# A depthwise convolution's opening: the outer transform's load behind the images' first two loads, the weights' loads dealt out over four written-out parts

## The chip, the cores and the metric

One core of a Trainium2 chip runs the whole program. The metric is device time in microseconds (us), the median of several executions; it does not contain the host's work.

## The reference

Two layers act on 32 images of 96 channels and 56 x 56 pixels, all in float32 outside the quantised products. Layer 0 is a depthwise 7 x 7 convolution with bias, a layer norm over the channels, a two-layer perceptron with exact GELU, a scale per channel and a residual. Layer 1 takes each image as 3136 tokens, applies a Fourier transform over the tokens between two products and two batch norms, then a quantised perceptron, each with a residual. The change touches the convolution alone:

```
h = jax.lax.conv_general_dilated(x, conv_w, window_strides=(1, 1), padding=((3, 3), (3, 3)),
        dimension_numbers=('NCHW', 'OIHW', 'NCHW'), feature_group_count=dim)
h = h + conv_b[None, :, None, None]
...
```

## The kernel before

The program has two phases. `conv_phase` convolves all 32 images and writes the result to `h_dram` in DRAM; `image_phase` then runs everything else, image by image. Between them stand short blocks that fold the batch norms into the weights (GpSimd, called POOL, and VectorE, called DVE) and set constant rows.

`conv_phase` works in 24 parts of 4 channels. For part n:

- SyncE (SP) issues four loads of x into `xpad` (`load_x`, L257; 32 partitions of 12,544 B each). `load_x(n)` waits until POOL has copied part n - 2 out of that buffer.
- POOL copies the padded pixels into `xblk` (`to_blocks`, L299), in two copies.
- TensorE (PE) transposes `xblk` into PSUM (`turn_bank`, L382, 30 transposes a part); ScalarE (ACT) moves each of the eight banks to `xt` (`move_out`, L343).
- ACT issues four loads of the filters' rows from DRAM into `wt` (`load_filters`, L322; 128 pieces of 1,536 B each, 192 KB a load) and lays them out as Toeplitz matrices (`lay_out`, L334, eight copies).
- PE multiplies (L401, 24 matmuls of 448 columns, in eight groups of three), DVE adds the bias and writes `h` (L438), SP stores `h` (`store`, L262, 112 partitions of 14,336 B).

The work of part n + 1 on ACT and the transposes of part n + 1 on PE are interleaved with the matmuls of part n. Each engine runs its own instruction list in order: `parts` (L243) makes a loop of 11 turns with two parts each, and writes out the last two. In a part SP issues `load_x(n + 2)`, waits until DVE has finished part n (L282), and issues the store of n. So the load of x for part n + 3 follows the store of part n.

DMAs that SP issues go through one hardware queue (q1 in the trace), those of ACT through another (q10), each in order on every one of the 16 DMA engines.

Ahead of the parts stands an opening:

- The filters go through DRAM. SP loads the 7 x 7 taps, DVE spreads them into shifted rows (L414, L419), ACT stores these rows in DRAM with four DMAs (L349, 96 pieces of 3,024 B each), waits until all are there, and only then issues `load_filters(0)` (L322).
- SP issues `load_x(0)`, then the load of `transform` (L272, the outer Fourier transform, 112 partitions of 12,768 B), then `load_x(1)`, and then all 54 loads of the weights (L275) one after the other. Only behind these comes the loop, whose first action is `load_x(2)`.
- `transform` lies in `h`, slot 1, which part 1 will write. DVE deals its columns out to `outer_dft` (L427, L430) ahead of the loop.

Two of the 54 loads fill the odd and the even rows of `outer_inv`: 57 partitions of 12,544 B each. The others are small, many of them single columns. Nothing waits for the weights until the folds behind the last part (POOL and DVE).

Of the kernel before, what the change touches and what calls it, by code (L numbers as in the profile page):

```python
# [17 lines left out]
PT = 112  # L18
# [4 lines left out]
K1 = PT // 2 + 1  # L23
NS = (K1 + 1) // 2
# [6 lines left out]
NPART = C // CC  # L31
# [8 lines left out]
FROW = 9  # L40
WINDOW = 2 * BIN - 1
FIRST_X = BX - 4
SLOTS_T = 4
FOLD_STEPS = 11
LN0_EPS, LN_EPS, BN_EPS = 1e-5, 1e-5, 1e-5
# [122 lines left out]
def hybrid_layers(nc: bass.Bass, x, filters, conv_b, ln_g, ln_b, w1, b1, w2, b2, layer_scale,  # L168
                  aw1, bn1, r, i_, rb, ib, aw2, bn2, fw1, fb1, fw2, fb2,
                  ident_c, fa_c, fb_c, ib_c, ia_c, out):  # L170
    NB = x.shape[0]
    h_dram = nc.dram_tensor("h_tokens", (NPART, PT, NB * NQ * CC), F32, kind="Internal").ap()
    t1_dram = nc.dram_tensor("residual_stream", (NB, C, NTOK), F32, kind="Internal").ap()
    g_dram = nc.dram_tensor("outer_spectrum", (NQ, ROWS, H2), F32, kind="Internal").ap()
    v_dram = nc.dram_tensor("inner_inverse", (NS, PT, C), F32, kind="Internal").ap()
    f_dram = nc.dram_tensor("row_filters", (BR, C, WINDOW * TAPS), F32, kind="Internal").ap()
    x_img = x.rearrange("b c h w -> b c (h w)")
    out_img = out.rearrange("b c h w -> b c (h w)")
    with ExitStack() as ctx:
        wts = Weights(ctx, nc)  # L180
        with ExitStack() as staging:
            raw = RawWeights(staging, nc)
            loads = weight_loads(wts, raw, ln_g, ln_b, w1, b1, w2, b2, layer_scale, aw1, bn1, r, i_, rb, ib, aw2,
                                 bn2, fw1, fb1, fw2, fb2, ident_c, fa_c, fb_c, ib_c, ia_c)
            conv_phase(nc, x_img, filters, f_dram, conv_b, ident_c, fa_c, h_dram, wts, raw, loads)
        image_phase(nc, x_img, h_dram, t1_dram, g_dram, v_dram, wts, out_img)


def conv_phase(nc, x_img, filters, f_dram, conv_b, ident_c, fa_c, h_dram, wts, raw, loads):
    NB = x_img.shape[0]  # L190
    NTB = -(-(NYB + 1) // SLOTS_T)
    NT = 2 * NTB
    NSUM = 2 * CC
    with ExitStack() as ctx:
# [16 lines left out]
        transform = h[:, 1, :, :, :, :].rearrange("p b y e c -> p (b y e c)")[:, 7 * FROW:7 * FROW + NQ * 2 * K1]  # L211

        consts_loaded = ctx.enter_context(nc.semaphore("c_consts_loaded"))
        weights_loaded = ctx.enter_context(nc.semaphore("c_weights_loaded"))
# [4 lines left out]
        passed = ctx.enter_context(nc.semaphore("c_passed"))  # L219
        taps_loaded = ctx.enter_context(nc.semaphore("c_taps_loaded"))  # L220
        transform_loaded = ctx.enter_context(nc.semaphore("c_transform_loaded"))
        rows_zeroed = ctx.enter_context(nc.semaphore("c_rows_zeroed"))
        rows_made = ctx.enter_context(nc.semaphore("c_rows_made"))
        rows_stored = ctx.enter_context(nc.semaphore("c_rows_stored"))
# [15 lines left out]
        def channels(n, c=0, count=CC):  # L240
            return bass.ds(n * CC + c, count)

        def parts(eng, part):  # L243

            with eng.Fori(0, NPART // 2 - 1) as g:
                part(g * 2, g, 0, True, True)
                part(g * 2 + 1, g, 1, True, True)
            part(NPART - 2, NPART // 2 - 1, 0, True, False)
            part(NPART - 1, NPART // 2 - 1, 1, False, False)

        @block.sync
        def _(sp):
            def load_x(n, slot):

                sp.wait_ge(blocked.sem, blocked.at(n - 2))
                for c in range(CC):
                    sp.dma_start(xpad[c * NB:(c + 1) * NB, slot, TOP:TOP + SIDE, :].rearrange("b y x -> b (y x)"),  # L257
                                 x_img[:, channels(n, c, 1), :].rearrange("b o t -> (b o) t")
                                 ).then_inc(x_loaded[slot].sem, 16)

            def store(n, slot):
                sp.dma_start(h_dram[bass.ds(n, 1), :, :].rearrange("o p f -> (o p) f"),  # L262
                             h[:, slot, :, :, :, :].rearrange("p b y e c -> p (b y e c)")
                             ).then_inc(h_stored[slot].sem, 16)

            sp.dma_start(spare[:, 1, 0:7 * FROW], filters[:, (SIDE - 4) * FROW:(SIDE + 3) * FROW]
                         ).then_inc(taps_loaded, 16)
            sp.dma_start(ident[:, :], ident_c).then_inc(consts_loaded, 16)
            sp.dma_start(bias[:, :], bass.AP(conv_b.tensor, 0, [[0, PT], [1, C]])).then_inc(consts_loaded, 16)
            sp.wait_ge(pads_zeroed, 3)  # L270
            load_x(0, 0)
            sp.dma_start(transform, fa_c.rearrange("p q m -> p (q m)")).then_inc(transform_loaded, 16)  # L272
            load_x(1, 1)
            for dst, src in loads:
                sp.dma_start(dst, src, allow_slow_non_contiguous=True).then_inc(weights_loaded, 16)  # L275

            def part(n, g, slot, has_next, has_second):
                if has_second:
                    load_x(n + 2, slot)

                sp.wait_ge(h_ready.sem, h_ready.at(n))
                sp.sem_inc(passed, 1)  # L282
                store(n, slot)

            parts(sp, part)
            sp.wait_ge(weights_loaded, 16 * len(loads))
            for slot in range(2):
                sp.wait_ge(h_stored[slot].sem, h_stored[slot].at(NPART // 2 - 1))
# [29 lines left out]
        def _(act):  # L318
# [18 lines left out]
            def move_out(n, slot, k):  # L337

                half, j = k // NTB, k % NTB
                w = min(SLOTS_T, NYB + 1 - SLOTS_T * j)  # L340

                act.wait_ge(turned.sem, turned.at(n, k))
                nc.scalar.copy(xt[:, slot, :, half, :, SLOTS_T * j:SLOTS_T * j + w],  # L343
                               psum[0:KB, k % 4, 0:w * NB * CC].rearrange("p (s c b) -> p c b s", b=NB, c=CC)
# [14 lines left out]
            def part(n, g, slot, has_next, has_second):  # L359
                if has_next:  # L360
                    load_filters(n + 1, 1 - slot)
                    for c in range(CC):
                        for k in range(NT * c // CC, NT * (c + 1) // CC):
                            move_out(n + 1, 1 - slot, k)
                        lay_out(n + 1, g + slot, 1 - slot, c)

            parts(act, part)

        @block.tensor
        def _(pe):  # L370
            def turn_bank(n, slot, k):
# [7 lines left out]
                width = NB * CC  # L379
                for s in range(min(SLOTS_T, NYB + 1 - SLOTS_T * j)):  # L380
                    at = KB * (SLOTS_T * j + s)
                    last = pe.transpose(psum[0:KB, k % 4, s * width:(s + 1) * width],  # L382
# [29 lines left out]
        @block.vector  # L412
        def _(dve):
            nc.vector.memset(spare[:, 0, 0:BR * WINDOW * TAPS], 0.0).then_inc(rows_zeroed, 1)  # L414
            dve.wait_ge(rows_zeroed, 1)
            dve.wait_ge(taps_loaded, 16)
            for row in range(BR):
                at = SIDE - 4 - FIRST_X
                nc.vector.tensor_copy(row_filters[:, row, at:at + 7, BR - 1 - row:BR + 6 - row], taps7[:, :, 1:8]  # L419
                                      ).then_inc(rows_made, 1)  # L420
            dve.wait_ge(consts_loaded, 32)
            dve.wait_ge(transform_loaded, 16)
            columns = transform.rearrange("p (q m) -> p q m", m=2 * K1)
            for j in range(2):
                for part_ in range(2):
                    at, count = NS * (2 * j + part_), NS - j
                    nc.vector.tensor_copy(wts.outer_dft[0:PT, :, at:at + count],  # L427
                                          columns[:, :, K1 * part_ + j:K1 * (part_ + 1):2])
                    if j:
                        nc.vector.memset(wts.outer_dft[0:PT, :, at + count:at + NS], 0.0)  # L430

            def part(n, g, slot, has_next, has_second):
                dve.wait_ge(h_stored[slot].sem, h_stored[slot].at(g - 1))
                for k in range(NSUM):
                    c, half = k // 2, k % 2

                    dve.wait_ge(summed.sem, summed.at(n, k))
                    nc.vector.tensor_scalar(  # L438
                        h[:, slot, :, :, half, c],
                        psum[0:PT, 4 + k % 4, 0:NB * NYB].rearrange("p (b y) -> p b y", b=NB),  # L440
                        bias[:, channels(n, c, 1)], None, ALU.add).then_inc(h_ready.sem, 1)

            parts(dve, part)
            dve.wait_ge(weights_loaded, 16 * len(loads))
            fold_weights(nc, dve, wts, raw, batch_norms, dve_done)

# [926 lines left out]
```

## Time and profile before

| | us |
|---|---|
| three executions | 4280.88, 4281.11, 4283.36 |
| their median | 4281.11 |
| profiled execution: span from the first to the last instruction | 4284.2 |
| first matmul of part 0 | at 51.97 |
| last convolution matmuls begin | at 608.5 |

No time of the profiled execution is listed beside its span, so the span stands for it. PE is busy 3901.8 us of the span (91%), DVE 2888.6 (67%), ACT 2482.4 (58%), POOL 1798.8 (42%). Busy shares are averages over both phases; what the opening costs is read from timelines of its first 200 us, engine by engine. In them a line gives the start, the time until the end of the merged instructions, engine and source line, what is written from what, the count, and in brackets how long the engine was idle before, and who released it. Engine names with a q (SPq, ACTq) are the sequencers that issue DMAs: their time is that of issuing, not of the transfer.

### The profile page before, as it was taken

How to read it: one execution, taken by the hardware profiler on the slowest of the kernel's cores; microseconds unless marked ns; L12 is line 12 of the kernel's file. 1: busy time of each engine (PE TensorE's matmuls, PEld its weight loads, DVE VectorE, ACT ScalarE, POOL GpSimd, SP SyncE). 2: the span in 40 equal slices, each digit the busy share in tenths (PEclk: the TensorE clock that was granted, in tenths of full speed). 3: DMA queues.
4: the chain of work that ended last, by engine and by line, in shares of the span. 5: the costliest groups of instructions: out<-in, count | busy, mean ns of one | idle time of the engine just before them, and what ended most of it. 6: DMA issues, size and time to landing. Idle time of an engine off the chain costs nothing.

```text
span 4284.2 us, 82719 instructions
## 1 busy us (share of the span) xinstructions
PE 3901.8 (91%) x21010; PEld 2783.0 (65%) x21010; DVE 2888.6 (67%) x9311; ACT 2482.4 (58%) x5250; POOL 1798.8 (42%) x2437
## 2 busy tenths in 40 slices
PE   5999986899999999999999999999999999999985
PEld 2444444677777777777777777777777777777764
DVE  2333333477777777777777777777777777777765
ACT  2333422466666666666666666666666666666654
POOL 1111153444444444444444444444444444444421
PEclk8999997899999999999999999999999999999986
DMA  6656543444444444444444444444444444444431
GB/s 151 176 160 179 157 127 77 117 112 125 121 120 123 124 123 122 122 124 123 125 126 123 122 126 123 125 126 126 125 126 123 125 126 126 126 125 126 113 97 53
DMA packets 402345, 535.27 MB, mean 125 GB/s; under 512 B 218553, under 2 KB 378793, under 8 KB 382761
## 3 DMA queue, kind: packets, MB, share of 16 engines
q1 hardware_dynamic: 387852, 513.23, 44.5%
q10 hardware_dynamic: 14272, 20.04, 1.9%
q14 instruction: 198, 1.62, 0.1%
q8 instruction: 23, 0.38, 0.0%
HBM read 296.64 MB, written 236.50 MB: 124 GB/s over the span
## 4 chain that ended last, share of the span: by engine, by line
PE 70%; POOL 4%; issue 2%; DVE 2%; ACT 2%; DMA 1%; POOLq 0%; SPq 0%; DVEq 0%; ACTq 0%
PE psum L1013 12%; PE psum L1019 11%; PE psum L1053 7%; PE psum L1041 7%; PE psum L1033 5%; PE psum L1082 4%; POOL h_norm L724 4%; PE psum L1064 4%; PE psum L1075 3%; PE psum L1110 3%; PE psum L1103 2%; PE psum L1062 2%; PE psum L1063 2%; PE psum L1095 2%; PE psum L1025 2%
## 5 line engine op out<-in xcount | busy, mean ns | idle before, releaser
L707 POOL TENSOR_TENSOR scales<-sums,minus_half 112x4 f32<-112x4 f32 (+1 forms) x480 | 648.9, 1354 | 1090.9 <-DVE sums L874 1088.5
L753 POOL TENSOR_TENSOR both<-plus,minus 128x224 f32<-128x224 f32 (+2 forms) x768 | 504.4, 679 | 759.5 <-DVE minus L932 384.6
L1013 PE MATMUL psum<-hn,w_sb 96*128 96x448 f32 x1344 | 580.4, 570 | 1.6 <-ACT hn L774 1.6
L1019 PE MATMUL psum<-hid,w_sb 128*96 128x448 f32 x1344 | 548.7, 544 | 13.7 <-ACT hid L789 13.5
L789 ACT ACTIVATE hid<-psum,b_sb 128x448 f32<-128x448 f32 x672 | 412.6, 636 | 216.5 <-PE psum L1013 183.0
L401 PE MATMUL c_psum<-c_xt,c_toeplitz 128*112 128x448 f32 x1152 | 479.3, 554 | 47.2 <-ACT c_xt L343 22.7
L807 ACT ACTIVATE uw<-psum,spec 128x224 f32<-128x224 f32 (+2 forms) x768 | 359.5, 521 | 250.0 <-PE psum L1053 249.9
L724 POOL TENSOR_SCALAR h_norm<-h,sums,scales 112x96 f32<-112x96 f32 x896 | 454.2, 521 | 76.9 <-PE psum L1006 67.9
L438 DVE TENSOR_SCALAR c_h<-c_psum,c_bias 112x448 f32<-112x448 f32 x192 | 198.9, 1036 | 407.6 <-PE c_psum L401 407.6
L829 ACT ACTIVATE xn<-t_rows,offsets,scales 112x96 f32<-112x96 f32 x896 | 344.4, 458 | 102.1 <-POOL offsets L741 102.1
L1053 PEld LDWEIGHTS psum<-inner_dft,inner 112*128 112x128 f32 x2816 | 362.3, 193 | 61.4 <-issue 38.5
L916 DVE SCALAR_TENSOR_TENSOR act<-psum,scales,below 112x192 f32<-112x192 f32 x896 | 310.5, 408 | 133.8 <-PE psum L1033 119.9
L1013 PEld LDWEIGHTS psum<-hn,w_sb 96*128 96x128 f32 x1344 | 264.9, 205 | 205.6 <-issue 180.2
L1053 PE MATMUL psum<-inner_dft,inner 112*128 112x112 f32 x2816 | 379.0, 276 | 7.5 <-DVE minus L932 4.5
L932 DVE SCALAR_TENSOR_TENSOR plus<-psum,spec,uw 128x224 f32<-128x224 f32 (+2 forms) x768 | 326.2, 425 | 65.7 <-ACT uw L807 62.3
L1019 PEld LDWEIGHTS psum<-hid,w_sb 128*96 128x96 f32 x1344 | 207.3, 164 | 217.9 <-issue 196.2
L1041 PE MATMUL psum<-act,outer_dft 113*116 113x192 f32 x1792 | 336.4, 331 | 12.6 <-DVE act L916 12.6
L1033 PE MATMUL psum<-aw_sb,t 96*112 96x192 f32 x1792 | 332.8, 328 | 2.8 <-DVE t L894 2.8
L401 PEld LDWEIGHTS c_psum<-c_xt,c_toeplitz 128*112 128x112 f32 x1152 | 195.0, 181 | 214.3 <-issue 202.0
L845 ACT CAST h<-psum 128x448 f16<-128x448 f32 x672 | 312.2, 537 | 28.3 <-PE psum L1103 25.7
L932 DVE SCALAR_TENSOR_TENSOR minus<-psum,spec,uw 128x224 f32<-128x224 f32 (+2 forms) x768 | 323.9, 422 | 0.0
L894 DVE SCALAR_TENSOR_TENSOR t<-psum,b_sb,x_sb 96x448 f32<-96x448 f32 x224 | 228.9, 1022 | 121.0 <-PE psum L1019 93.5
(97 smaller groups left out, 7047.3 us busy)
## 6 DMA issues: line engine op xcount, KB each, us to landing
outer_spectrum<-outer SPq DMA_DIRECT2D x224, 336.0 KB
inner<-outer_spectrum SPq DMA_DIRECT2D x32, 1764.0 KB, 11.5
c_xpad<-x SPq DMA_DIRECT2D x96, 392.0 KB, 11.2
h_tokens<-c_h SPq DMA_DIRECT2D x24, 1568.0 KB, 8.4
h<-h_tokens SPq DMA_DIRECT2D x32, 1176.0 KB, 18.2
x_sb<-x SPq DMA_DIRECT2D x32, 1176.0 KB, 7.5
residual_stream<-t SPq DMA_DIRECT2D x224, 168.0 KB, 2.0
inner_inverse<-unmixed SPq DMA_DIRECT2D x224, 168.0 KB, 2.8
```

Of the source, the lines that this page charges most:

```text
L401: last = pe.matmul(psum[0:PT, 4 + k % 4, 0:NB * NYB], toeplitz[:, c, half, BR * d:BR * (d + 1), :].rearrange("p t x -> p (t x)"), xt[:, sl ...
L707: nc.gpsimd.tensor_tensor(scales[which][:, at:at + w], su[:, :, 5], minus_half[:, 0:w], ALU.pow).then_inc(ready.sem, 1)
L724: last = nc.gpsimd.tensor_scalar(h_norm[:, c % 3, j, :].rearrange("p (k c) -> p k c", c=CC), h[:, :, q, :], sums[0][:, q, 3:4], scales[0][ ...
L753: last = nc.gpsimd.tensor_tensor(both[:, g % 2, kind, 0:w, k * PT // 2:(k + 1) * PT // 2], half(plus), half(minus), ALU.subtract if k else ...
L789: nc.scalar.activation(hid[:, c % 2, m, :], bank("M1", c, m, CW, 128), ACT.Gelu, bias=b1_sb[:, m:m + 1]).then_inc(gelu_done.sem, 1)
L807: last = nc.scalar.activation(uw[:, c % 2, k, 0:w * PT // 2].rearrange("p (s k) -> p s k", s=w), re, ACT.Identity, bias=spec[:, kind, shif ...
L932: last = nc.vector.scalar_tensor_tensor(out=dst[:, c % 2, k, 0:w * PT // 2].rearrange("p (s k) -> p s k", s=w), in0=im, scalar=spec[:, kin ...
L1013: pe.matmul(bank("M1", c, m, CW, 128), w1_sb[:, m * 128:(m + 1) * 128], hn[:, c * CW:(c + 1) * CW], start=True, stop=True).then_inc(m1_mad ...
L1019: last = pe.matmul(dst, w2_sb[:, m, :], hid[:, c % 2, m, :], start=(m == 0), stop=(m == KF - 1))
L1033: last = pe.matmul(dst[:, j * H2:(j + 1) * H2], t1[:, c % 4, at:at + PT], aw1_sb[:, :], start=True, stop=True)
L1041: last = pe.matmul(dst[:, j * H2:(j + 1) * H2], outer_dft[:, CH * c + 2 * m + j, :], act1[:, (2 * c + m) % 4, j, :], start=True, stop=True)
L1053: last = pe.matmul(dst[:, u * PT:(u + 1) * PT], inner[:, at:at + 128], inner_dft[:, :], start=True, stop=True)
```

## The change

- `parts` writes out the first four parts and loops over the nine pairs behind them; the last two stay written out. Behind each of the first four it calls a function `between`.
- SP's opening is now `load_x(0)`, `load_x(1)`, `transform`, and no weights. SP's `between(n)` is `load_weights(n)`: every fourth load of the list from the n-th on, so 14, 14, 13 and 13 loads behind the stores of parts 0 to 3.
- DVE's `between(0)` is the dealing out of `transform`, now behind part 0. It ends with a wait for its own four copies, since part 1 writes over `transform`.

```
+EARLY = 4
...
-        def parts(eng, part):
-
-            with eng.Fori(0, NPART // 2 - 1) as g:
+        def parts(eng, part, between=lambda n: None):
+
+            for n in range(EARLY):
+                part(n, n // 2, n % 2, True, True)
+                between(n)
+            with eng.Fori(EARLY // 2, NPART // 2 - 1) as g:
...
             load_x(0, 0)
+            load_x(1, 1)
             sp.dma_start(transform, fa_c.rearrange("p q m -> p (q m)")).then_inc(transform_loaded, 16)
-            load_x(1, 1)
-            for dst, src in loads:
-                sp.dma_start(dst, src, allow_slow_non_contiguous=True).then_inc(weights_loaded, 16)
...
-            parts(sp, part)
+            def load_weights(n):
+                for dst, src in loads[n::EARLY]:
+                    sp.dma_start(dst, src, allow_slow_non_contiguous=True).then_inc(weights_loaded, 16)
+
+            parts(sp, part, load_weights)
...
-            dve.wait_ge(transform_loaded, 16)
...
+            def keep_transform(n):
+                if n:
+                    return
+                dve.wait_ge(transform_loaded, 16)
...
+                                              ).then_inc(transform_kept, 1)
...
+                dve.wait_ge(transform_kept, 4)
...
-            parts(dve, part)
+            parts(dve, part, keep_transform)
```

SP's list at the opening, before (`c_xpad` is the buffer of x, `c_h` with `outer_dft_c` the transform):

```order
L257 DMA c_xpad<-x 32x3136 x4
L272 DMA c_h<-outer_dft_c 112x3192
L257 DMA c_xpad<-x 32x3136 x4
L275 DMA ident<-identity 128x128
L275 DMA inner_inv<-inner_inv_c 112x112
L275 DMA outer_inv<-outer_inv_c 57x3136 x2
L275 DMA outer_inv<-outer_inv_c 1x3136
L275 DMA ln_gb<-ln_g 96x1
```

and now (`h_tokens<-c_h` is the store of part 0):

```order
L262 DMA c_xpad<-x 32x3136 x8
L278 DMA c_h<-outer_dft_c 112x3192
L262 DMA c_xpad<-x 32x3136 x4
L267 DMA h_tokens<-c_h 112x3584
L290 DMA ident<-identity 128x128
L290 DMA outer_inv<-outer_inv_c 1x3136
```

The x of parts 0, 1 and 2 and the transform come first; the weights begin behind the store of part 0.

SP's list of now at part 2, from the load of x for part 4 on:

```order
L262 DMA c_xpad<-x 32x3136 x4
L267 DMA h_tokens<-c_h 112x3584
L290 DMA outer_inv<-outer_inv_c 57x3136
L290 DMA ln_gb<-ln_b 96x1
L290 DMA scale_column<-layer_scale 96x1
L290 DMA fw_f<-fw 128x3x96
L290 DMA bn_row<-bn_mean 112x192
```

One of the two loads with 57 partitions now stands between the store of part 2 and the x of part 5, which follows nine more small loads; the other stands in the same place behind part 3.

DVE's list at the opening, before:

```order
L414 MEMSET c_h 96x3024
L419 COPY c_h<-c_h 96x7x7 x4
L427 COPY outer_dft<-c_h 112x28x29 x2
L427 COPY outer_dft<-c_h 112x28x28
L430 MEMSET outer_dft 112x28
```

and now:

```order
L421 MEMSET c_h 96x3024
L426 COPY c_h<-c_h 96x7x7 x4
L451 TENSOR_SCALAR c_h<-c_psum,c_bias 112x448 x8
L438 COPY outer_dft<-c_h 112x28x29 x2
L438 COPY outer_dft<-c_h 112x28x28
```

The eight additions of part 0 now stand ahead of the transform's copies.

## Rows read from the trace of the kernel before

**Rows 1.** The page, first line: the profiled execution's span.

```profile
span 4284.2 us, 82719 instructions
```

**Rows 2.** Timeline of PE, opening and first parts: start us, duration us, instructions, [idle before].

```profile
51.97 4.82 PE L401 MATMUL c_psum<-c_xt,c_toeplitz 128*112 128x448 f32 x6 [17.73 <-ACT c_toeplitz L334]
...
59.86 0.60 PE L382 MATMUL c_psum<-c_ident,c_xblk 128*128 128x128 f32 x4
60.30 2.42 PE L401 MATMUL c_psum<-c_xt,c_toeplitz 128*112 128x448 f32 x6
...
77.15 2.48 PE L401 MATMUL c_psum<-c_xt,c_toeplitz 128*112 128x448 f32 x6 [0.76 <-DVE c_h L438]
85.62 1.11 PE L382 MATMUL c_psum<-c_ident,c_xblk 128*128 128x128 f32 x4 [5.98 <-POOL c_xblk L299]
86.52 3.40 PE L401 MATMUL c_psum<-c_xt,c_toeplitz 128*112 128x448 f32 x6
...
107.03 2.50 PE L401 MATMUL c_psum<-c_xt,c_toeplitz 128*112 128x448 f32 x6 [0.74 <-DVE c_h L438]
...
131.58 3.54 PE L401 MATMUL c_psum<-c_xt,c_toeplitz 128*112 128x448 f32 x6 [1.91 <-ACT c_xt L343]
...
155.56 2.50 PE L401 MATMUL c_psum<-c_xt,c_toeplitz 128*112 128x448 f32 x6 [0.75 <-DVE c_h L438]
...
204.05 2.50 PE L401 MATMUL c_psum<-c_xt,c_toeplitz 128*112 128x448 f32 x6 [0.74 <-DVE c_h L438]
```

**Rows 3.** Timeline of ACT and its DMA issues (ACTq), same columns.

```profile
27.18 1.80 ACTq L322 DMA_DIRECT2D c_wt<-row_filters  x4
...
33.87 0.97 ACT L343 COPY c_xt<-c_psum 128x512 f32<-128x512 f32 x2 [0.27 <-PE c_psum L382]
50.39 0.77 ACT L334 COPY c_toeplitz<-c_wt 128x336 f32<-128x336 f32 x1 [15.55 <-DMA c_wt<-row_filters]
...
124.41 1.48 ACT L334 COPY c_toeplitz<-c_wt 128x336 f32<-128x336 f32 x2 [11.12 <-DMA c_wt<-row_filters]
...
146.89 1.50 ACT L334 COPY c_toeplitz<-c_wt 128x336 f32<-128x336 f32 x2 [7.38 <-DMA c_wt<-row_filters]
```

**Rows 4.** Timeline of SP's DMA issues, opening and two later parts.

```profile
8.64 7.45 SPq L275 DMA_DIRECT2D outer_inv<-outer_inv_c  x3
...
41.62 4.18 SPq L275 DMA_DIRECT2D scale_row<-layer_scale  x1
...
71.77 1.88 SPq L257 DMA_DIRECT2D c_xpad<-x  x4
...
130.64 0.34 SPq L262 DMA_DIRECT2D h_tokens<-c_h  x1
```

**Rows 5.** DMA queues from 15 to 20 us: packets, MB, share of 16 engines.

```profile
q1 hardware_dynamic: 130, 1.24, 74.9%
q10 hardware_dynamic: 133, 0.35, 27.6%
```

**Rows 6.** DMA queue of SP from 34 to 46 us, same columns.

```profile
q1 hardware_dynamic: 344, 0.91, 19.5%
```

**Rows 7.** Timeline of POOL: the copies for parts 0, 2, 5 and 23.

```profile
13.87 3.51 POOL L299 COPY c_xblk<-c_xpad 128x1920 f32<-128x1920 f32 x2 [10.57 <-DMA c_xpad<-x]
...
81.97 3.52 POOL L299 COPY c_xblk<-c_xpad 128x1920 f32<-128x1920 f32 x2 [51.78 <-DMA c_xpad<-x]
...
147.25 3.52 POOL L299 COPY c_xblk<-c_xpad 128x1920 f32<-128x1920 f32 x2 [19.38 <-DMA c_xpad<-x]
...
577.98 3.52 POOL L299 COPY c_xblk<-c_xpad 128x1920 f32<-128x1920 f32 x2 [19.21 <-PE c_psum L382]
```

**Rows 8.** Timeline of DVE: the transform's copies, and the fold behind the convolution.

```profile
19.23 2.04 DVE L427 COPY outer_dft<-c_h 112x812 f32<-112x812 f32 x4 [13.78 <-DMA c_h<-outer_dft_c]
...
632.87 0.35 DVE L1297 SCALAR_TENSOR_TENSOR aw_sb<-aw_sb,scale 96x192 f32<-96x192 f32 x1 [3.65 <-POOL scale L1273]
```

**Rows 9.** Windows of 10 us: busy time of the engines, granted clock (PEclk), DMA share, GB/s.

```profile
40.00:50.00 10.00, 0.00 (x0) 0.00 (x0) 0.00 (x0) 0.00 (x0) 0.00 (x0) 0.50 0.37 115
```

More of the change, by code:

```diff
@@ L221, in conv_phase @@
         transform_loaded = ctx.enter_context(nc.semaphore("c_transform_loaded"))
+        transform_kept = ctx.enter_context(nc.semaphore("c_transform_kept"))
         rows_zeroed = ctx.enter_context(nc.semaphore("c_rows_zeroed"))
@@ L421, in _ @@
             dve.wait_ge(consts_loaded, 32)
-            dve.wait_ge(transform_loaded, 16)
[L423 to L430, printed above, removed]
+            def keep_transform(n):
+                if n:
+                    return
+                dve.wait_ge(transform_loaded, 16)
+                columns = transform.rearrange("p (q m) -> p q m", m=2 * K1)
+                for j in range(2):
+                    for part_ in range(2):
+                        at, count = NS * (2 * j + part_), NS - j
+                        nc.vector.tensor_copy(wts.outer_dft[0:PT, :, at:at + count],
+                                              columns[:, :, K1 * part_ + j:K1 * (part_ + 1):2]
+                                              ).then_inc(transform_kept, 1)
+                        if j:
+                            nc.vector.memset(wts.outer_dft[0:PT, :, at + count:at + NS], 0.0)
+                dve.wait_ge(transform_kept, 4)
             def part(n, g, slot, has_next, has_second):
```

## The prediction

> **What bounds the kernel now.** The profile's own time is its span, 4284.2 us [rows 1], 3.1 above the median of the runs, 4281.1; I sum against the span and carry the difference over. A measurement of this kernel can tell about 0.2%, 8.6 us, from no change.
>
> I read the timeline of PE first. Its first matmul stands at 51.97 us, after 17.73 us of idle time that ACT's layout of the filters ended [rows 2]. In ACT's timeline that layout begins at 50.39, released by the load of the filter rows; everything else of ACT's was done at 34.84 (33.87 + 0.97). That load was issued at 27.18, when the rows were in DRAM, so it took 23.2 us [rows 3]. The DMA queues say why. From 34 to 46 us SP's queue keeps only 19.5% of 16 engines busy, 3.1 engines, and moves 0.91 MB [rows 6]: these are the two 57-partition loads of the outer inverse, which run on three engines. Where both queues have work they take turns packet by packet: 130 packets of q1 against 133 of q10 from 15 to 20 us [rows 5]. The filter rows need 36 packets on each engine (four loads of 128 pieces, 8 pieces and an end mark per engine each), so on those three engines they stand behind up to 36 large ones.
>
> A second hole follows: in part 1 PE is idle for 5.98 us, until POOL has copied the x of part 2 [rows 2], which came at 81.97 [rows 7] because SP could issue it only at 71.77, behind all weights [rows 4].
>
> From then on a part takes about 24.2 us ((204.05 - 107.03) / 4 [rows 2]). Part 1 without its hole and without the slow matmuls behind it (1.11 and 3.40 us against 0.60 and 2.42) takes 107.03 - 77.15 - 5.98 - 1.5 = 22.4 [rows 2]. The rest is waiting for the filter rows: in part 2 they land at 124.41, 17.4 us after its first matmul, and ACT then needs 7.2 us until PE can begin the next part at 131.58 [rows 2, 3]. So each part is already short of the filters' load, and anything that delays it is paid by PE.
>
> At the end of the phase, POOL's copies for part 23 follow PE's transposes (at 577.98 [rows 7]), then POOL folds the batch norms, and DVE waits for that at 632.87 [rows 8]. A lead won early reaches the image phase whole; that phase is not touched.
>
> **The change, part by part.**
>
> *Opening.* The transform's load swaps places with the x of part 1 in the same queue, so the filters' stores see the same large packets as before: stored at about 27.2, as now, 0 gained. Then the weights are gone and the x of part 2 is there instead (issued at about 17.4, when POOL has copied part 0: 13.87 + 3.51 [rows 7]), 8 large packets per engine. A round of one large packet and one filter packet costs 16 x 5 / 130 = 0.62 us, a 1.5 KB packet alone half of a 3 KB one: 27.6% x 80 / 133 / 2 = 0.08 us [rows 5]. Issue at 27.2, 2 us until packets flow (an estimate: 27.2 plus the four issues' 1.8 [rows 3]), 8 rounds 5.0, 28 single packets 2.3: 36.5. If three of x's packets have passed by then, 34.6. ACT is not ready before 34.84. I take 35.5, so 50.39 - 35.5 = 14.9 won. Far ends: 34.8 (15.6 won), and 41 if all seven packets of the transform are still ahead as well (7 x 0.62 = 4.3 more; 9.4 won).
>
> *Clock.* The granted clock was 0.50 from 40 to 50 us, the level of 1.2 GHz [rows 9]; the first two groups of part 0 reach the transposes at 59.86, 2.5 us later than at full speed (two rounds of 2.69 us, 0.27 of it transposes that don't overlap) [rows 2]. With about 3 us of idle time ahead instead of 17.73, the row nearest to it is 131.58 (3.54 against 2.42 after 1.91 idle [rows 2]): 1.4 lost with the transposes, 1.1 won. Ends: 0 and 2.5.
>
> *Part 1.* The x of part 2 is there by about 35. The hole goes: 5.98 + 1.5 = 7.5 won. What is late next is the filters' load of part 2; it is issued beside the store of part 0 and 14 weights' loads, all small, and its turn comes against small packets instead of x's large ones, so it is no later than now. In part 2, likewise, PE's wait goes: 131.58 - 107.03 = 24.55 becomes 22.4, 2.1 won [rows 2] (ends 0 and 2.1).
>
> *SP's queue in parts 0 and 1.* 41 small loads took SP from 45.80 to 71.77 [rows 4], 0.63 us each, so 14 take 8.8 and the x of part 3 is issued that much later. Now x lands 16.6 us after the store's issue (147.25 - 130.64 [rows 4, 7]), with POOL's copies at 20.1, and PE wants it 2.5 us into the next part but one: about 25 when parts last 22.4. Slack 4.9. The 8.8 us of issuing pass mostly while the store drains. I take no stall; ends 0 and 3.9.
>
> *Parts 2 and 3, the 57-partition loads.* 0.91 MB in 12 us is 76 GB/s [rows 6]; 57 x 12,544 B = 715 KB take 9.4 us, 0.49 for each of 19 packets on an engine. On three engines the filter rows' 36 turns now meet 7 packets of the store and 19 of this load instead of 7 and 8 of x: 11 x 0.49 = 5.4 us later. Part 3: 17.4 + 5.4 + 7.2 = 30.0 against 155.56 - 131.58 = 24.0, 6.0 lost. Part 4, issued early as behind 131.58 (landing 15.3 after the part's start: 146.89 - 131.58 [rows 2, 3]), with about 2 us of x still queued: 15.3 + 2 + 5.4 + 7.2 = 29.9 against 24.2, 5.7 lost. The x behind each such load lands about 29.5 after the store (16.6 + 9.4 + 3.5 for the small loads, between 0 and the 8.2 that SP takes to issue 13 of them, as most drain beside the large one), with POOL 33.0; PE wants it at 30 + 0.9 + 2.5 = 33.4, so the same delay covers it; I add 1.7 in part 5 for what slips, with its slow matmuls. Lost: 13.4. Ends: 0, if the filter rows had their turns before the large load starts, and 22 (both loads at 9.4 in full, 18.8, and 3 of slow clock).
>
> The Trainium skill (DMA: Bandwidth & Descriptors, Why a DMA increments its semaphore by 16 and not by 1) says that a DMA uses the largest number of engines up to 16 that divides its slowest dimension; for 57 that is 3, and the trace agrees with 3.1. The same page (Anatomy of one DMA) fits 2.0 us plus bytes at 436 GB/s to a DMA of the GpSimd path; by that a 715 KB load would take 3.6 us, an estimate, and the sum would come out near the first rival's; the measured 9.4 decides.
>
> *DVE.* The transform's copies (2.04 us [rows 8], 2.1 with the memsets) now stand between parts 0 and 1. PE has four banks of sums, 4 x 2.69 = 10.8 us of work, before it misses DVE. Cost 0; with that cover gone 2.1.
>
> *Written-out parts.* The loop's branch stands ahead of part 2 at 107.03, whose idle time of 0.74 us is that of 77.15, 0.76, where no branch stands [rows 2]: nothing won by two fewer turns. The jump into the loop now comes while PE runs; nearest row the same, 0; the far end is a fetch as slow as a load of x under traffic, 81.97 - 71.77 = 10.2 [rows 4, 7].
>
> The Trainium skill (Runtime: NRT & Kernel Launch, Instruction fetch mechanics) says that a taken branch out of the prefetched window stalls for a fetch; the loop's rows show no such stall here.
>
> **Sum.** Won 14.9 + 1.1 + 7.5 + 2.1 = 25.6, lost 13.4: 12.2. The span becomes 4272.0; against the runs' median, 4268.9, so 4269.
>
> **The rivals.**
>
> 1. *The large loads hide.* Nothing of the 13.4 is paid, because the filter rows get through ahead of the large packets: they are issued half a microsecond to two before the store. Then 25.6 won: 4255.5. Against it, the rows of the opening: 23.2 us for the same load behind such packets. 0.17.
>
> 2. *The opening comes forward less.* The change does not hold the transform back: it swaps it within one queue, and the x of part 2 joins. If the filter rows land at 41, 9.4 is won there and the sum is 6.7: 4274.4. For it: q1 and q10 alternate whatever q1 carries. Against it: by 26 us the queue has moved what is ahead of that x. 0.14.
>
> 3. *SP itself is held, and the kernel is slower.* [...] Before, 11 loads from 8.64 to 45.80 took 37.2 us, 30 more than 11 x 0.63 [rows 4]; for one large load that is 15. Then SP needs 15 + 8.2 + 1.9 = 25 us for weights and x behind part 2 (1.88 for x [rows 4]), inside part 3's 30. It decides from there: if the stop is 30 for each, the store of part 3 and all behind it come 14 late, twice: 28 - 12.2 = 16 slower, 4297. 0.08.
>
> **How the numbers follow.** The forecast, 6 to 18 won, has 0.61; of it 0.51 lies beyond 8.6. With rival 1 (0.17) and a little of rival 2 (0.04) faster has 0.72. Within 0.2%: 0.20, from the rest of the forecast and of rival 2. Slower 0.08, rival 3. The range goes from 4256, rival 1, to 4277, where rival 2 meets some of the unknown costs.
>
> **What would show it.** In the changed profile: the filters' stores end near 27; ACT's first layout near 35.5, PE's first matmul near 37; no hole of 6 us in part 1; parts 1 and 2 at about 22.4; ACT's filter waits in parts 3 and 4 some 5 us longer and these parts near 30; the fold behind the convolution some 12 us earlier; images as before. It is wrong if the first layout stays beyond 41, if parts 3 and 4 last 24, or if SP still issues weights when part 3 or 4 ends.

## The result and the profile after

The changed kernel takes 4447.44 us (median; 4439.77 to 4449.08) against 4281.13 of the kernel before, a ratio of 1.0384, 95% interval 1.0369 to 1.0399. Forecast were 4269 and a gain. The profiled execution took 4449.08, its span 4447.3, 163.1 more than that of before.

The convolution did what was hoped of it. POOL's fold behind it, the 31.03-us operation, begins at 569.45 instead of 582.29, 12.84 us earlier (in the runs below with the old convolution it begins between 580.10 and 583.59):

```profile
569.45 31.03 POOL L1286 TENSOR_TENSOR scale<-scale,halves 112x192 f32<-112x192 f32 x1
```

The loss is in the image phase, which the diff does not touch. The page of the changed kernel (groups by line, engine and operation, with busy time, mean ns of one and the idle time before them; ahead of them the queue of instruction fetches: packets, MB, share) shows:

```profile
q14 instruction: 339, 2.78, 0.2%
...
L1032 PE MATMUL psum<-hid,w_sb 128*96 128x448 f32 x1344 | 608.1, 593 | 99.1 <-ACT hid L802 99.1
L1026 PE MATMUL psum<-hn,w_sb 96*128 96x448 f32 x1344 | 601.3, 587 | 1.6 <-ACT hn L787 1.6
L802 ACT ACTIVATE hid<-psum,b_sb 128x448 f32<-128x448 f32 x672 | 406.6, 636 | 329.4 <-issue 189.9
```

The same rows of the kernel before:

```profile
q14 instruction: 198, 1.62, 0.1%
...
L1019 PE MATMUL psum<-hid,w_sb 128*96 128x448 f32 x1344 | 548.7, 544 | 13.7 <-ACT hid L789 13.5
L1013 PE MATMUL psum<-hn,w_sb 96*128 96x448 f32 x1344 | 580.4, 570 | 1.6 <-ACT hn L774 1.6
L789 ACT ACTIVATE hid<-psum,b_sb 128x448 f32<-128x448 f32 x672 | 412.6, 636 | 216.5 <-PE psum L1013 183.0
```

The operations and their counts are the same. Before, ACT waited at this activation for PE; now "issue" ends most of its idle time: no semaphore, no data, no DMA of the kernel. PE in turn waits 85 us more for ACT (99.1 against 13.7), and its matmuls on these lines take longer. ACT's list of waits (in total, times, longest) gives the count:

```profile
ACT hid L802 <- issue: 189.9, 28, 7.4
```

The image loop has 29 turns and so branches back 28 times. One such place in ACT's timeline:

```profile
1061.61 0.72 ACT L787 ACTIVATE hn<-psum,ln_gb 96x448 f32<-96x448 f32 x1 [0.88 <-PE psum L1019]
1068.95 1.68 ACT L802 ACTIVATE hid<-psum,b_sb 128x448 f32<-128x448 f32 x3 [6.62 <-issue]
```

and in PE's:

```profile
1070.68 4.78 PE L1032 MATMUL psum<-hid,w_sb 128*96 128x448 f32 x6 [3.96 <-ACT hid L802]
```

The same place in the first experiment below, which is without the waits:

```profile
1059.70 2.50 PE L1032 MATMUL psum<-hid,w_sb 128*96 128x448 f32 x6 [0.40 <-ACT hid L802]
```

The trace has ACT's branch at 1061.67 and its next instruction at 1068.76, 7.1 us later; an instruction fetch of 8,192 B lands in between, at 1067.4. PE waits 3.96 us of it and then runs six matmuls in 4.78 us, which take 2.50 where it waited 0.40. From 1000 to 4000 us PE's granted clock (the column behind its busy time, as a share of full speed) is 0.93, in the first experiment 0.97. Changed kernel:

```profile
1000.00:4000.00 3000.00, 2776.09 (x15497) 0.93 0.44 117
```

First experiment:

```profile
1000.00:4000.00 3000.00, 2841.22 (x16416) 0.97 0.46 124
```

So the waits are paid twice. The spans of these two runs lie 183.8 us apart (4447.3 and 4263.5). PE waits 85 us longer for this activation (99.1 against 13.9), and the same 21010 matmuls keep it busy 102 us longer (3994.1 against 3892.0); its other idle time is a little shorter.

**The books.** From ACT's branch records: its first branch back in the image loop stands at 947.96 (before 964.11), a turn lasts 115.67 us in the mean of 28 (before 109.29), and 260.5 us follow the last branch (before 259.9). So 16.2 won ahead of the loop, 28 x 6.38 = 178.6 lost in it, 0.6 lost behind it: 163.1, the difference of the spans. The old convolution's runs below have their first branch between 958.98 and 964.57, so the 16.2 are uncertain by some us.

### The profile page after: what moved, and what is told of

The parts are those of the page before. It is cut to its first block, busy times and chain, and to the rows that moved or that the text cites. A ratio compares the mean times of both kernels' runs of the same rounds, so it can differ in the third digit from the quotient of the medians.

```text
span 4447.3 us, 82470 instructions
## 1 busy us (share of the span) xinstructions
PE 3994.1 (90%) x21010; PEld 2821.8 (63%) x21010; DVE 2885.5 (65%) x9311; ACT 2475.0 (56%) x5250; POOL 1806.1 (41%) x2437
## 3 DMA queue, kind: packets, MB, share of 16 engines
q14 instruction: 339, 2.78, 0.2%
## 4 chain that ended last, share of the span: by engine, by line
PE 67%; issue 7%; POOL 4%; DVE 2%; ACT 2%; DMA 1%; ACTq 0%; POOLq 0%; DVEq 0%; SPq 0%
PE psum L1032 12%; PE psum L1026 10%; PE psum L1066 7%; PE psum L1054 7%; PE psum L1046 5%; POOL h_norm L737 4%; PE psum L1077 3%; PE psum L1088 3%; PE psum L1095 3%; PE psum L1123 3%; PE psum L1116 2%; PE psum L1075 2%; PE psum L1076 2%; PE psum L1108 2%; PE psum L1038 2%
## 5 line engine op out<-in xcount | busy, mean ns | idle before, releaser
L720 POOL TENSOR_TENSOR scales<-sums,minus_half 112x4 f32<-112x4 f32 (+1 forms) x480 | 670.2, 1398 | 1191.5 <-DVE sums L887 1189.7
L1032 PE MATMUL psum<-hid,w_sb 128*96 128x448 f32 x1344 | 608.1, 593 | 99.1 <-ACT hid L802 99.1
L1026 PE MATMUL psum<-hn,w_sb 96*128 96x448 f32 x1344 | 601.3, 587 | 1.6 <-ACT hn L787 1.6
L408 PE MATMUL c_psum<-c_xt,c_toeplitz 128*112 128x448 f32 x1152 | 476.6, 551 | 29.4 <-ACT c_xt L350 22.9
L1032 PEld LDWEIGHTS psum<-hid,w_sb 128*96 128x96 f32 x1344 | 223.7, 177 | 330.1 <-issue 222.7
L1066 PEld LDWEIGHTS psum<-inner_dft,inner 112*128 112x128 f32 x2816 | 377.6, 200 | 73.3 <-issue 49.1
L1066 PE MATMUL psum<-inner_dft,inner 112*128 112x112 f32 x2816 | 390.9, 282 | 8.2 <-DVE minus L945 5.1
L1054 PE MATMUL psum<-act,outer_dft 113*116 113x192 f32 x1792 | 336.3, 331 | 12.6 <-DVE act L929 12.6
L408 PEld LDWEIGHTS c_psum<-c_xt,c_toeplitz 128*112 128x112 f32 x1152 | 194.2, 180 | 196.7 <-issue 182.1
```

The source lines that it names most:

```text
L408: last = pe.matmul(psum[0:PT, 4 + k % 4, 0:NB * NYB], toeplitz[:, c, half, BR * d:BR * (d + 1), :].rearrange("p t x -> p (t x)"), xt[:, sl ...
L720: nc.gpsimd.tensor_tensor(scales[which][:, at:at + w], su[:, :, 5], minus_half[:, 0:w], ALU.pow).then_inc(ready.sem, 1)
L1026: pe.matmul(bank("M1", c, m, CW, 128), w1_sb[:, m * 128:(m + 1) * 128], hn[:, c * CW:(c + 1) * CW], start=True, stop=True).then_inc(m1_mad ...
L1032: last = pe.matmul(dst, w2_sb[:, m, :], hid[:, c % 2, m, :], start=(m == 0), stop=(m == KF - 1))
L1054: last = pe.matmul(dst[:, j * H2:(j + 1) * H2], outer_dft[:, CH * c + 2 * m + j, :], act1[:, (2 * c + m) % 4, j, :], start=True, stop=True)
L1066: last = pe.matmul(dst[:, u * PT:(u + 1) * PT], inner[:, at:at + 128], inner_dft[:, :], start=True, stop=True)
```

## The convolution after

Timeline of PE: the first matmuls of parts 0 to 7 (the rows of L408), its wait for ACT ahead of part 0, and the holes at x in parts 2, 4 and 5 (the rows of L389):

```profile
36.70 3.46 PE L389 MATMUL c_psum<-c_ident,c_xblk 128*128 128x128 f32 x15 [15.29 <-ACT c_xt L350]
42.15 4.79 PE L408 MATMUL c_psum<-c_xt,c_toeplitz 128*112 128x448 f32 x6 [1.98 <-issue]
67.10 2.51 PE L408 MATMUL c_psum<-c_xt,c_toeplitz 128*112 128x448 f32 x6 [0.57 <-ACT c_xt L350]
89.24 2.51 PE L408 MATMUL c_psum<-c_xt,c_toeplitz 128*112 128x448 f32 x6 [0.57 <-ACT c_xt L350]
92.86 0.66 PE L389 MATMUL c_psum<-c_ident,c_xblk 128*128 128x128 f32 x4 [1.11 <-POOL c_xblk L306]
112.71 2.51 PE L408 MATMUL c_psum<-c_xt,c_toeplitz 128*112 128x448 f32 x6 [0.57 <-ACT c_xt L350]
135.68 2.50 PE L408 MATMUL c_psum<-c_xt,c_toeplitz 128*112 128x448 f32 x6 [0.76 <-DVE c_h L451]
143.78 1.11 PE L389 MATMUL c_psum<-c_ident,c_xblk 128*128 128x128 f32 x4 [5.60 <-POOL c_xblk L306]
165.33 2.48 PE L408 MATMUL c_psum<-c_xt,c_toeplitz 128*112 128x448 f32 x6 [0.76 <-DVE c_h L451]
170.38 0.77 PE L389 MATMUL c_psum<-c_ident,c_xblk 128*128 128x128 f32 x4 [2.57 <-POOL c_xblk L306]
192.09 2.50 PE L408 MATMUL c_psum<-c_xt,c_toeplitz 128*112 128x448 f32 x6 [0.74 <-DVE c_h L451]
...
216.47 2.48 PE L408 MATMUL c_psum<-c_xt,c_toeplitz 128*112 128x448 f32 x6 [1.92 <-ACT c_xt L350]
```

Against [rows 2] (and 180.07, where part 5 began before), what each stretch won (lost where negative), beside the forecast:

| stretch | before | after | won | forecast |
|---|---|---|---|---|
| to the first matmul | 51.97 | 42.15 | 9.8 | 14.9 |
| part 0 | 25.18 | 24.95 | 0.2 | 1.1 |
| part 1 | 29.88 | 22.14 | 7.7 | 7.5 |
| part 2 | 24.55 | 23.47 | 1.1 | 2.1 |
| part 3 | 23.98 | 22.97 | 1.0 | -6.0 |
| part 4 | 24.51 | 29.65 | -5.1 | -5.7 |
| part 5 | 23.98 | 26.76 | -2.8 | -1.7 |
| sum | 204.05 | 192.09 | 12.0 | 12.2 |

The sum came out, its parts did not. ACT's timeline (ACTq: its DMA issues) tells of the opening, and of parts 3 and 4:

```profile
32.04 2.64 ACTq L329 DMA_DIRECT2D c_wt<-row_filters  x4
34.77 1.28 ACT L350 ACT_TABLE_LOAD   x1 [34.77 <-issue]
36.06 2.44 ACT L350 COPY c_xt<-c_psum 128x512 f32<-128x512 f32 x5
...
39.56 1.12 ACT L350 COPY c_xt<-c_psum 128x512 f32<-128x512 f32 x2 [0.27 <-PE c_psum L389]
40.58 0.78 ACT L341 COPY c_toeplitz<-c_wt 128x336 f32<-128x336 f32 x1
...
126.66 1.48 ACT L341 COPY c_toeplitz<-c_wt 128x336 f32<-128x336 f32 x2 [7.05 <-DMA c_wt<-row_filters]
156.38 1.47 ACT L341 COPY c_toeplitz<-c_wt 128x336 f32<-128x336 f32 x2 [7.13 <-DMA c_wt<-row_filters]
```

ACT issues the load back as soon as the stores are done: at 32.04, not at 27.2. What the profile has of these four DMAs (tile `c_wt`, 30 to 40 us):

```profile
L329 ACTq DMA_DIRECT2D c_wt<-row_filters x4: 353/454/1288, 32.0 to 34.2; - x4
...
DMA to landing us min/median/max: 2.9/3.6/3.9
```

The last was issued at 34.2 and none took longer than 3.9, so all rows were back by 38.1: about 6 us, where 8.3 was forecast (35.5 - 27.2), instead of 23.2 [rows 3]. ACT was not ready for them. Its table load and its eight copies of part 0 stand behind that issue in its list and end at 40.68 (39.56 + 1.12); the layout follows without idle time, at 40.58. In part 3 the filter rows came 13.95 us after the first matmul (126.66 - 112.71), not 22.8: the 57-partition load did not delay them. What it delayed is the x behind it. SP's DMA issues behind the stores of parts 2 and 3:

```profile
112.99 0.33 SPq L267 DMA_DIRECT2D h_tokens<-c_h  x1
113.77 0.77 SPq L290 DMA_DIRECT2D outer_inv<-outer_inv_c  x1
...
130.21 1.82 SPq L262 DMA_DIRECT2D c_xpad<-x  x4
...
142.45 10.91 SPq L290 DMA_DIRECT2D spec<-i  x4
153.74 1.88 SPq L262 DMA_DIRECT2D c_xpad<-x  x4
```

and POOL's copies of that x:

```profile
140.12 3.52 POOL L306 COPY c_xblk<-c_xpad 128x1920 f32<-128x1920 f32 x2 [24.53 <-DMA c_xpad<-x]
166.72 3.52 POOL L306 COPY c_xblk<-c_xpad 128x1920 f32<-128x1920 f32 x2 [23.09 <-DMA c_xpad<-x]
```

The x of part 5 lands 27.1 us after the store of part 2 (forecast 29.5). The forecast held that harmless, because part 3 would be as late through its filters; part 3 took 23 us, so in part 4 PE had to wait for that x, 5.60 us. The four `spec` loads behind the store of part 3 took SP 10.91 us, where four others took 2.27 at 127.90, and the x of part 6 came later by it. The hole of 1.11 us in part 2 is of the same kind: the 14 weights' loads behind the store of part 0 took SP from 67.75 to 79.40, 11.7 us where 8.8 was forecast, and the x of part 3 stands behind them.

## Experiments

What had to be explained first is ACT's wait after each branch back. ACT's part of the image loop has 315 instructions in both kernels. Counted in the built programs, it begins at place 331 of ACT's instruction list before and at place 415 after: the four written-out parts put 84 more ahead of it. Theory A: the place of that loop in ACT's list decides whether it must be fetched anew in each turn. Its rivals: the change elsewhere (the loads' order, the other engines' lists), and the mere number of instructions ahead. The experiments ran on three chips, on which the kernel before took 4283.52, 4282.93 and 4284.19 us.

| run | place of ACT's loop | gap behind its branch, us (median) | fetch packets | mean turn, us |
|---|---|---|---|---|
| before | 331 | 0.24 | 198 | 109.29 |
| changed | 415 | 7.27 | 339 | 115.67 |
| e1_act_looped | 331 | 0.24 | 198 | 109.27 |
| e2_before_pad84 | 415 | 7.34 | 339 | 115.87 |
| e3_before_pad174 | 505 | 0.23 | 199 | 109.24 |
| e4_after_pad90 | 505 | 0.23 | 199 | 109.40 |
| e8_before_pad340 | 671 | 7.41 | 341 | 115.87 |
| e9_before_pad212 | 543 | 7.36 | 340 | 115.99 |

**The changed kernel with ACT's parts in the loop again.** `parts` gets the number of written-out parts as an argument; SP, PE, POOL and DVE keep theirs.

```
-            for n in range(EARLY):
+            for n in range(early):
...
-            parts(act, part)
+            parts(act, part, early=0)
```

> The changed kernel, but ACT alone keeps the old loop of 11 turns, so that ACT's list is the old one, instruction for instruction; SP, DVE, PE and POOL stay written out. Theory A (ACT's image loop, moved 84 instructions along in ACT's list, waits for its own instructions after each branch back: 28 waits of about 7 us): the waits go and the convolution's gain stays, 4281.1 - 12.8 = 4268 us. Theory B (the image phase is slower because of what the convolution leaves behind: the later weights, the transform dealt out by DVE behind part 0, or the longer lists of the other engines): 4447 us as with the whole change.

Measured: 4267.35 us (4263.74 to 4270.11), ratio to before 0.9963 (0.9949 to 0.9977). The waits are gone, and the fold begins at 566.24. Theory A stands; the change on the other engines is not the cause.

**The kernel before with 84 idle increments** of a semaphore that nobody waits for, behind ACT's last part of the convolution: the whole cost without any of the change.

```
             parts(act, part)
+            for _ in range(84):
+                act.sem_inc(passed, 1)
```

> The kernel before, with 84 one-word semaphore increments on ACT's list between the convolution and the image phase, which nothing waits for; all else as before. Theory A: the image loop stands where it stands in the changed kernel, 28 waits of 6 to 7 us come back, 4281 + 173 = about 4455 us. Theory B: 84 increments cost at most some us beside POOL's fold, 4281 to 4286 us.

Measured: 4467.45 us, ratio 1.0429 (1.0414 to 1.0445). ACT's list of waits:

```profile
ACT hid L791 <- issue: 193.3, 28, 7.4
```

84 increments that take part in nothing cost 183.9 us against the kernel before on the same chip, 4283.52.

**The same with 174.**

```
+            for _ in range(174):
+                act.sem_inc(passed, 1)
```

> The kernel before with 174 such increments, 90 more than in the run with 84. Theory A, with blocks of a fixed length: the loop has moved on into the next block and fits again, 4281 to 4288 us. Theory C (it is the number of ACT's instructions, not where the loop stands): at least as slow as with 84, 4455 us or more. Theory B: 4281 to 4290 us, as with 84.

Measured: 4281.82 us, ratio 0.9998 (0.9988 to 1.0007). With more increments the cost is gone: it is the place, not the number. The same activation waits for PE again:

```profile
ACT hid L791 <- PE psum L1015: 179.2, 196, 5.6
```

**The changed kernel with 90 increments** at the same spot, which puts the loop at 505 as well.

```
+            for _ in range(90):
+                act.sem_inc(passed, 1)
```

> The changed kernel, ACT written out too, with 90 such increments more on ACT's list ahead of the image phase. Theory A: the loop fits again though ACT's list is longer than ever, 4268 to 4275 us. Theories B and C: 4447 us or more.

Measured: 4271.23 us, ratio 0.9971 (0.9959 to 0.9983). The change as it stands, with ACT's loop moved out of the bad place, is a gain.

**How the places repeat.** 340 and 212 increments in the kernel before put the loop at 671 and 543, which are 256 and 128 behind 415.

```
+            for _ in range(340):
+                act.sem_inc(passed, 1)
```

> The kernel before with 340 increments on ACT's list, 256 more than the 84 that brought the waits and 166 more than the 174 that did not. Theory A with blocks of 256 instructions: the loop stands in the same place within the blocks as with 84, and the 28 waits are back, about 4465 us. If the blocks have another length, or if only the first kilobytes matter: 4281 to 4290 us.

```
+            for _ in range(212):
+                act.sem_inc(passed, 1)
```

> The kernel before with 212 increments on ACT's list, 128 more than the 84 that brought the waits. If ACT's instructions come and go in blocks of 128 (the fetches in the traces move 8,192 bytes each, 64 bytes an instruction), the loop stands in the same place within its blocks as with 84 and waits: about 4465 us. With blocks of 256 it fits: 4281 to 4290 us.

One execution each: 4469.77 and 4473.57 us, with the waits back in both. So the bad places repeat at 128 instructions, as far as these three show.

**DVE's loop moved.** DVE's image loop, 443 instructions, already shows a gap of about 5 us behind its branch in the kernel before. Base: the first experiment.

```
             dve.wait_ge(consts_loaded, 32)
+            for _ in range(155):
+                dve.sem_inc(passed, 1)
```

> The run with ACT looped, and 155 semaphore increments at the head of DVE's list, in DVE's idle time ahead of the first addition, so that DVE's image loop stands elsewhere too. DVE already waits about 5 us after each of its 28 branches back in the kernel before. If such a wait costs what ACT's costs, up to 28 x 4.7 = 130 us less than 4267; if DVE's has cover, since PE's next sums are not ready by then, 4267 with DVE's waits gone.

Measured: 4281.48 us, ratio to before 0.9997 (0.9988 to 1.0006), 14.1 above the first experiment. Neither expectation came: the gap shrinks from 4.66 to 4.09 us but stays, the fetches fall from 198 to 171 (28 x 5 of DVE's in place of 28 x 6), and the kernel gets slower. A turn lasts 109.77 in the mean against 109.27, 28 x 0.50 = 14.0; ahead of the loop the profiled executions differ by another 5.8, about as much as those of the old convolution do among themselves. PE's list of waits has 23.0 where the first experiment has 12.6:

```profile
PE psum L1056 <- DVE act L931: 23.0, 32, 4.1
```

Why fewer fetches cost time on PE is open. This move of DVE's loop cost 0.50 us a turn, ACT's 6.38; what DVE's gap itself costs is not shown, as it never went away.

**The transform's load held until the filters' stores are done** (base: the first experiment), for the 4.9 us that the stores were late.

```
+            sp.wait_ge(rows_stored, 16 * BR)
             sp.dma_start(transform, fa_c.rearrange("p q m -> p (q m)")).then_inc(transform_loaded, 16)
```

> The run with ACT looped, and SP waits until the filter rows are in DRAM before it issues the transform and the x of part 2. Theory: the opening was won by less than forecast because those two take turns with the filters' stores packet by packet; held back, the rows are stored at 22 to 25 us instead of 32, the first matmul comes at 31 to 34 instead of 42, and the kernel takes 4258 us. Rival: the stores take their time by themselves, or the transform and x, now later, are missed instead: 4267 or more.

Measured: 4270.89 us, ratio 0.997 (0.9959 to 0.9981), no better than its base. ACT's timeline:

```profile
22.49 2.24 ACTq L330 DMA_DIRECT2D c_wt<-row_filters  x4
...
41.72 0.79 ACT L342 COPY c_toeplitz<-c_wt 128x336 f32<-128x336 f32 x1 [10.99 <-DMA c_wt<-row_filters]
```

The stores do end 9.4 us earlier (31.89 in the base), so the transform and the x behind it had held them up; but the load back now meets the same packets and takes 19.2 us.

**The 57-partition loads split** into 48 rows at their old place and 9 at the end of the list (base: the first experiment).

```
-        ... (wts.outer_inv[0:2 * K1:2, :, :], ia_c[0:K1]),
-        (wts.outer_inv[1:2 * K1:2, :, :], ia_c[K1:2 * K1]), ...
+        ... (wts.outer_inv[0:96:2, :, :], ia_c[0:48]),
+        (wts.outer_inv[1:96:2, :, :], ia_c[K1:K1 + 48]), ...
+    loads += [(wts.outer_inv[96:2 * K1:2, :, :], ia_c[48:K1]), (wts.outer_inv[97:2 * K1:2, :, :], ia_c[K1 + 48:2 * K1])]
```

> The run with ACT looped, and each of the two loads with 57 partitions in two, 48 partitions in its old place and 9 at the end of the list. Theory: those loads on three engines hold up the x of parts 5 and 6, PE's holes of 5.6 and 2.6 us and the slow matmuls behind them go, 4257 to 4260 us. Rival: the x is late because of SP's issuing of 13 loads, 4267 us.

Measured: 4259.85 us, ratio 0.9946 (0.9932 to 0.996), 7.5 below its base. PE's holes in parts 4 and 5 fall from 4.98 and 1.51 us to:

```profile
137.72 0.65 PE L389 MATMUL c_psum<-c_ident,c_xblk 128*128 128x128 f32 x4 [1.98 <-POOL c_xblk L306]
...
160.50 0.66 PE L389 MATMUL c_psum<-c_ident,c_xblk 128*128 128x128 f32 x4 [0.26 <-POOL c_xblk L306]
```

**Split, and the transform's load held until the first filter rows are back** rather than stored.

```
+            sp.wait_ge(filter_loaded[0].sem, filter_loaded[0].at(0))
             sp.dma_start(transform, fa_c.rearrange("p q m -> p (q m)")).then_inc(transform_loaded, 16)
```

> The run with the split loads, and SP waits until the first filter rows are back in the core before it issues the transform and the x of part 2. Theory (in the opening the filters' two ways share every engine with those loads, packet by packet): stored at 22.5 as in the run that held them for the stores alone, back at about 27 instead of 40, first matmul at 32 to 34 instead of 41.5, 4251 us. Rival (the transform and the x of part 2, now issued at 27, come too late for parts 0 and 1, or PE waits for ACT's copies instead): 4257 us or more.

Measured: 4251.11 us, ratio 0.9922 (0.9909 to 0.9936), the fastest version. ACT's timeline:

```profile
22.41 1.80 ACTq L330 DMA_DIRECT2D c_wt<-row_filters  x4
...
30.11 0.77 ACT L342 COPY c_toeplitz<-c_wt 128x336 f32<-128x336 f32 x1
```

SP's issue of the transform, which waits for the rows:

```profile
28.12 0.31 SPq L279 DMA_DIRECT2D c_h<-outer_dft_c  x1
```

PE's:

```profile
26.23 3.46 PE L390 MATMUL c_psum<-c_ident,c_xblk 128*128 128x128 f32 x15 [5.27 <-ACT c_xt L351]
31.66 2.48 PE L409 MATMUL c_psum<-c_xt,c_toeplitz 128*112 128x448 f32 x6 [1.96 <-issue]
```

The filters are stored early and are back at 28.12, after 5.7 us; ACT's copies, again, come last. The first matmul stands 9.8 us ahead of the split alone (41.46), the fold 8.4 (548.67 against 557.04).

## Why the prediction was wrong

**The step that failed** is the one on the written-out parts, together with the sentence that a lead "reaches the image phase whole; that phase is not touched". It priced the jump into the loop of the convolution once, at 0, with a far end of 10.2 us, and found no stall in that loop's rows. It did not ask what instructions added to an engine's list do to the loops further down that list. The wait is of the size of the far end, 7.27 us behind a branch, but it comes 28 times, in another phase, and a turn pays 6.38 for it, as waits of PE and as slower matmuls: 178.6 us. The rule from the Trainium skill quoted there (Runtime: NRT & Kernel Launch, Instruction fetch mechanics) names this stall: a taken branch whose target lies outside the window of instructions at hand waits for a fetch. The image loop agrees, with 0.24 us behind the branch where nothing is fetched and 7.27 where five packets are. The same page of the Trainium skill speaks of two blocks of 16 KiB with 256 instructions each, by which one takes 64 B, an estimate. Here the packets carry 8,192 B (2.78 MB / 339), 128 instructions by that estimate, and the bad places repeat at 128. The measurement decides.

**The opening** was mis-sized: 9.8 in place of 14.9, by two steps. "The filters' stores see the same large packets as before" was wrong: behind the transform the x of part 2 now follows, and the stores ended 4.9 us later. Held back until the stores were done, these loads let them end at 22.49; no run tells the two loads' shares apart. And "ACT is not ready before 34.84" was taken as fixed, but ACT's copies stand behind the issue of the filters' load in its list, so they moved with the stores, to 40.68, and ended after the rows were back. The load back itself was faster than forecast, about 6 us against 8.3. Rival 2, with 9.4 won there, has the nearer number by luck: it expected the rows to land at 41, and they had landed by 38.1.

**The clock**: 1.1 forecast, 0.2 measured in part 0. The first six matmuls take 4.79 us, as slow as before [rows 2]. The forecast had about 3 us of idle time ahead of them; PE still stands idle ahead of its transposes, 15.29 us until 36.70, since they wait for the same copies of ACT. In the last experiment, with 5.27 us there, they take 2.48.

**Part 1** was right, 7.7 against 7.5. **Part 2** won half of its 2.1: for SP's queue the forecast has "I take no stall", and PE stood 1.11 us at the x of part 3.

**The 57-partition loads** cost 6.9 us net in parts 3 to 5 (1.0 won, 5.1 and 2.8 lost) against 13.4, and by another path. The filter rows got through ahead of them, as rival 1 had it; the x behind them did not. The split shows this path: with 48 rows the holes at x nearly go. Of the prediction's own signs of being wrong, that parts 3 and 4 last 24 us, half came: part 3 lasted 23.0, part 4 29.65.

**Rival 3**, SP held, came in a small form: 10.91 us for four issues behind the store of part 3, once and not for 30 us.

Without ACT's wait the change gives 4267.35 or 4271.23 us, by the two ways of taking the wait away. So the sum of the convolution's terms stood, but by luck, because errors met: the gain of the opening was 5.1 too high and the loss in parts 3 to 5 6.5 too high.

## What to carry to other kernels

Code added anywhere in an engine's list moves every loop behind it, and a loop that was held can come to be fetched anew in every turn, as ACT's of 315 instructions was here: compare the count of instruction fetches, and the idle time ended by "issue" in the first instruction behind the branch, between the two profiles, before reading anything else. Idle semaphore increments ahead of the loop tell whether its place is the cause, and cure it if their number is right: 90 did here, while 84, 212 and 340 in the kernel before brought the waits and 174 did not. And ask of every wait that the change shortens what stands behind it in the same engine's list: here the copies of ACT. A load that runs on few DMA engines can harm first what stands behind it in its own queue, as the two of 57 partitions did with x; splitting them won 7.5 us.

## What the runs showed of the hardware

- The fetches come in 8,192 B. ACT's loop of 315 instructions is fetched anew in every turn at places 415, 543 and 671, with five packets, and not at all at 331 and 505. DVE's, of 443, is fetched at each place tried, with six packets a turn at 524 and 559 and five at 714.
- One picture fits all of this, and is only argued from these places and packet counts: a loop stays if it lies within three blocks of 128, and else is fetched whole with one block more (4 + 1 or 5 + 1). Worked out from the eight places above, it needs a start of the list that is some 58 to 76 instructions away from a block's edge, the same on both engines; no run measured that.
- A wait of 7.27 us behind ACT's branch costs 6.38 us a turn. DVE's gap of 4 to 5.4 us stands in every run, the kernel before included, so its price is not shown.
- Loads in SP's queue slow DMAs in ACT's: beside the transform and the x of part 2 the filters' stores ended at 31.89, and at 22.49 where these loads were held back; the load back took 19.2 us beside them and 5.7 where they were held back for it, too.
